# Scores in four PSUM banks instead of three, and the FFN's down products and the first tile's head transposes in fewer, longer groups

**Profiler page.** The page is one execution under the profiler, slowest core; times in us unless marked ns, Lnnn a source line. Parts: engine busy times, 40 slices in busy tenths (PEclk is TensorE's granted clock), DMA queues, the critical chain, the costliest instruction groups (busy, mean ns, idle before and its releaser), DMA issues.

```text
span 789.9 us, 17103 instructions
## 1 busy us (share of the span) xinstructions
PE 722.1 (91%) x4952; PEld 599.1 (76%) x4952; DVE 531.9 (67%) x1486; ACT 481.3 (61%) x1291; POOL 436.0 (55%) x592
## 2 busy tenths in 40 slices
PE   6988964999999999999999899999999999999967
PEld 5777753787878787878787777878787878787847
DVE  2798897286757575858575955757575757575732
ACT  2343622468585858585857684757575757585742
POOL 1433454465575656656565565748484747474722
PEclk9999985799999999999999999999999999999988
DMA  7444330451101010101010001010101010101000
GB/s 210 153 146 155 102 68 29 146 199 44 41 2 40 0 40 0 40 0 40 9 31 13 27 1 54 2 54 0 53 0 53 0 53 0 53 0 41 1 28 13
DMA packets 32786, 38.36 MB, mean 49 GB/s; under 512 B 8476, under 2 KB 22896, under 8 KB 32752
## 3 DMA queue, kind: packets, MB, share of 16 engines
q1 hardware_dynamic: 32752, 37.95, 15.1%
HBM read 29.55 MB, written 8.39 MB: 48 GB/s over the span
## 4 chain that ended last, share of the span: by engine, by line
PE 57%; issue 7%; DVE 7%; ACT 5%; POOL 4%; DMA 1%; ACTq 0%; SPq 0%; DVEq 0%; POOLq 0%
PE ps L423 34%; PE ps L625 4%; PE ps L584 3%; PE ps L611 3%; POOL pr L1389 3%; PE ps L602 2%; PE ps L596 2%; PE ps L629 2%; ACT pr L870 2%; PE ps L518 2%; PE ps L613 1%; PE ps L612 1%; PE ps L416 1%; DVE hT_lo L1140 1%; ACT hT_hi L909 1%
## 5 line engine op out<-in xcount | busy, mean ns | idle before, releaser
L1389 POOL TENSOR_SCALAR pr<-pr,rl 128x128 f32<-128x128 f32 (+1 forms) x256 | 107.7, 434 | 78.2 <-DVE rl L1173 77.5
L870 ACT ACTIVATE pr<-sm,mn 128x128 f32<-128x128 f32 (+1 forms) x256 | 113.6, 448 | 15.4 <-DVE mn L1167 14.6
L423 PE MATMUL ps<-hT_hi,w_hi 128*128 128x256 f32 (+1 forms) x352 | 105.4, 299 | 3.6 <-DVE hT_lo L1140 1.4
L1167 DVE CUSTOM_DVE_ANT_0 sm<-ps,wmask 128x128 f32<-128x128 f32 (+1 forms) x256 | 80.1, 355 | 35.0 <-PE ps L602 30.3
L423 PE MATMUL ps<-hT_hi,w_lo 128*128 128x256 f32 (+1 forms) x352 | 100.3, 285 | 0.0
L423 PE MATMUL ps<-hT_lo,w_hi 128*128 128x256 f32 (+1 forms) x352 | 99.4, 282 | 0.0
L1355 POOL TENSOR_TENSOR rn<-ss,nhalf 128x16 f32<-128x16 f32 x32 | 95.9, 2998 | 2.7
L830 ACT ACTIVATE sqb<-ps 128x512 f32<-128x512 f32 x64 | 37.9, 595 | 89.9 <-PE ps L423 83.6
L423 PE MATMUL ps<-wqkv_hi,yT_hi 128*128 128x512 f32 x192 | 80.1, 417 | 7.7 <-DVE arena L1012 5.1
L423 PE MATMUL ps<-wqkv_lo,yT_hi 128*128 128x512 f32 x192 | 77.2, 402 | 0.0
L423 PE MATMUL ps<-wqkv_hi,yT_lo 128*128 128x512 f32 x192 | 77.2, 402 | 0.0
(11 more groups left out here) (156 smaller groups left out, 2132.7 us busy)
## 6 DMA issues: line engine op xcount, KB each, us to landing
arena<-x SPq DMA_DIRECT2D x16, 256.0 KB, 3.6
ystream<-arena SPq DMA_DIRECT2D x16, 256.0 KB, 2.0
y_next<-ystream SPq DMA_DIRECT2D x16, 256.0 KB, 2.7
y_res<-ystream SPq DMA_DIRECT2D x16, 256.0 KB, 2.6
arena<-L_ffn_w SPq DMA_DIRECT2D x6, 640.0 KB
arena<-ctx SPq DMA_DIRECT2D x8, 256.0 KB, 3.9
arena<-mask_BxSxS_ik SPq DMA_DIRECT2D x8, 256.0 KB, 2.7
xmid<-arena SPq DMA_DIRECT2D x8, 256.0 KB, 2.0
```

Of the source, the lines that this page charges most:

```text
L423: last = mm(out, lhsT(a), rhs(b), start=(start and i == 0), stop=(stop and i == 2))
L870: A(pr[:, h % NS, a:b], sm[:, h % NS, a:b], ACT.Exp, bias=mn[:, h, t:t + 1], scale=-1.0, accum_out=ls[:, h, t:t + 1]).then_inc(e_done, 1)
L1167: V.tensor_tensor_reduce(sm[:, h % NS, a:b], bank(h % SB)[:, a:b], wmask[:, a:b], 1.0, -NEG, ALU.add, ALU.min, mn[:, h, t:t + 1]).then_inc ...
L1389: G.tensor_scalar(pr[:, h % NS, a:b], pr[:, h % NS, a:b], rl[:, h, t:t + 1], 1.0, ALU.mult, ALU.mult).then_inc(pn_done, 1)
```

**Old kernel.**

| | before |
|---|---|
| device time, three runs (us) | 794.18, 792.92, 789.53; median 792.92 |
| the profiled execution: time, span (us) | 791.66, 789.9 |
| TensorE busy (share of the span) | 722.1 us (91%) |
| VectorE, ScalarE, GpSimd busy | 67%, 61%, 55% |
| mean granted TensorE clock | 0.964 |
| share of the chain that ended last: TensorE | 57% |
| idle of TensorE before `tr_probs` (L611), all steps | 13.9 us, of which GpSimd's `normalise` ended 12.8 us |
| idle of ScalarE before `exps` (L870), all steps | 15.4 us, of which VectorE's `row_min` ended 14.6 us |

**Task.**

```python
def _layer(x, wqkv, qs, ksc, wo, lg, lb, w1, b1, w2, b2):
    h = shift_token(x)
    q, k, v = jnp.split(h @ wqkv, 3, axis=-1)          # 8 heads of 64
    q = l2norm(q) * qs
    k = l2norm(k) * ksc
    q, k = rotary_xpos(q, k)
    o = local_attention(q, k, v)                        # window 128: own block and the one before
    x = x + o @ wo
    h = shift_token(x)
    mu = h.mean(-1, keepdims=True)
    var = h.var(-1, keepdims=True)
    h = (h - mu) / jnp.sqrt(var + 1e-05) * lg + lb
    a, g = jnp.split(h @ w1 + b1, 2, axis=-1)
    x = x + (a * jax.nn.gelu(g, approximate=False)) @ w2 + b2
    return x
```

**Patch.**

- The scores of head h go to bank 0, 1, 2 or 6 (h modulo 4) instead of 0, 1 or 2 (h modulo 3). The fourth needs bank 6, so the weighted values of pairs 0, 1 and 2 now all go to bank 5 and those of pair 3 to bank 3; before they alternated between 5 and 6. `weighted(1)` and `weighted(2)` therefore wait for `low_oT` of the pair just before.
- TensorE's order: both transposes of the first tile follow `up(2)`; before, one stood ahead of it. Scores of pair 1 follow two down products instead of five, and nine are done before `tr_probs(0)` instead of seven; two more follow `tr_probs(3)`, and one `tr_probs(7)`. Scores of pair 2 follow `tr_probs(0)` (as the transposes of head 0 before), those of pair 3 `tr_probs(2)`, now ahead of `weighted(0)`.
- ScalarE's order: `heads_out(0)` and `(1)` stand ahead of `exps(5)` and `exps(7)`; before they stood behind `probs_T(3)` and `(5)`. `low_oT(0)` and `(1)` on VectorE move up by one head as well.

```diff
-    NS, SB = 4, 3
+    NS, SB = 4, 4
...
+        def scores_bank(h):
+            return bank((0, 1, 2, 6)[h % SB])
+
+        def output(pair):
+            return bank(3 if pair == PAIRS - 1 else 5)[:, 0:S]
...
                     elif 0 in parts:
-                        wait(pe, pT_done, HEADS * s)
+                        wait(pe, o_done, PAIRS * s)
...
                         if h >= SB:
                             pe.wait_ge(mn_done, T * (HEADS * s + h - SB + 1))
+                        elif h == SB - 1 and lf is not None:
+                            pe.wait_ge(u_raw, HC * s)
...
                 def weighted(pair):
 
-                    b = bank(5 + pair % 2)
+                    b = output(pair)
                     pe.wait_ge(pT_done, HEADS * s + 2 * pair + 2)
-                    if pair >= 2:
-                        pe.wait_ge(o_done, PAIRS * s + pair - 1)
-                    elif lf is not None:
+                    if 0 < pair < PAIRS - 1:
+                        pe.wait_ge(o_done, PAIRS * s + pair)
+                    elif pair == 0 and lf is not None:
                         pe.wait_ge(u_done, HC * s)
...
                 if F:
                     up(0)
                     up(1)
-                if A:
-                    tr_heads(0, 0)
                 if F:
                     up(2)
                 if A:
+                    tr_heads(0, 0)
                     tr_heads(0, 1)
...
                     scores_both(0)
-                    downs(5)
+                    downs(2)
+                    scores_own(1)
+                    scores_both(1)
+                    downs(9)
                     for h in range(HEADS + 1):
-                        if h in (0, 1, 3):
-                            scores_own((h + 3) // 2)
-                            scores_both((h + 3) // 2)
-                        if h == 0:
-                            downs(7)
                         if h < HEADS:
                             tr_probs(h)
+                        if h in (0, 2):
+                            scores_own(2 + h // 2)
+                            scores_both(2 + h // 2)
                         if isinstance(s, int) and s in (0, NB) and h == HEADS - 1:
                             bias_products(la)
-                        downs(min(10, 7 + (h + 1) // 2))
+                        downs({3: 11}.get(h, 0))
                         if h and h % 2 == 0 and h < HEADS:
                             weighted(h // 2 - 1)
...
                     high_u(0)
+                    gelu(2)
                 if la is not None:
                     queries_T()
-                if lf is not None:
-                    gelu(2)
-                if la is not None:
                     keys_T(0)
...
                     for h in range(HEADS):
+                        if h in (3, 5):
+                            heads_out((h - 3) // 2)
                         if h + 2 < HEADS:
                             exps(h + 2)
                         probs_T(h)
-                        if h >= 3 and h % 2:
-                            heads_out((h - 3) // 2)
+                        if h == HEADS - 1:
+                            heads_out(PAIRS - 2)
...
-                        if h >= 4 and h % 2 == 0:
-                            low_oT((h - 4) // 2)
+                        if h in (3, 5):
+                            low_oT((h - 3) // 2)
```

More of the change, by code:

```diff
@@ L513, in bias_products @@
                 pe.wait_ge(wb_in, 16 * WB_PARTS * (l + 1))
-                pe.wait_ge(mn_done, T * (HEADS * NB * l + HEADS - 2))
+                pe.wait_ge(mn_done, T * (HEADS * NB * l + HEADS - 1))
                 for c in range(HC):
@@ L593, in scores_own @@
                             pe.wait_ge(mn_done, T * (HEADS * s + h - SB + 1))
+                        elif h == SB - 1 and lf is not None:
+                            pe.wait_ge(u_raw, HC * s)
                     for h in (2 * pair, 2 * pair + 1):
                         r = slice(h % 2 * DH, h % 2 * DH + DH)
-                        mm(bank(h % SB)[:, 0:P], qT[r, pair, 0:P], kT[r, pair, 0:P], start=True, stop=True)
+                        mm(scores_bank(h)[:, 0:P], qT[r, pair, 0:P], kT[r, pair, 0:P], start=True, stop=True)
                 def scores_both(pair):
@@ L601, in scores_both @@
                         r = slice(h % 2 * DH, h % 2 * DH + DH)
-                        mm(bank(h % SB)[:, P:3 * P], qT[r, pair, P:S], kT[r, pair, :], start=True, stop=True)\
+                        mm(scores_bank(h)[:, P:3 * P], qT[r, pair, P:S], kT[r, pair, :], start=True, stop=True)\
                             .then_inc(s_mm2, 1)
@@ L880, in heads_out @@
                     wait(act, wo_mm, s)
-                    A(oT[0][:, pair, :], bank(5 + pair % 2)[:, 0:S], ACT.Copy).then_inc(o_high, 1)
+                    A(oT[0][:, pair, :], output(pair), ACT.Copy).then_inc(o_high, 1)
                 if isinstance(s, int) and s == NB:
@@ L1159, in low_oT @@
                     dve.wait_ge(o_high, PAIRS * s + pair + 1)
-                    V.tensor_tensor(oT[1][:, pair, :], bank(5 + pair % 2)[:, 0:S],
+                    V.tensor_tensor(oT[1][:, pair, :], output(pair),
                                     oT[0][:, pair, :].bitcast(F32), ALU.subtract).then_inc(o_done, 1)
@@ L1166, in row_min @@
                     for t, (a, b) in enumerate(((0, P), (P, 3 * P))):
-                        V.tensor_tensor_reduce(sm[:, h % NS, a:b], bank(h % SB)[:, a:b], wmask[:, a:b], 1.0,
+                        V.tensor_tensor_reduce(sm[:, h % NS, a:b], scores_bank(h)[:, a:b], wmask[:, a:b], 1.0,
                                                -NEG, ALU.add, ALU.min, mn[:, h, t:t + 1]).then_inc(mn_done, 1)
```

**Estimate beforehand.** TensorE's order was taken to set the time outside the heads' stage, ScalarE inside it. Losses of 0.3 and 0.2 us in each of 15 steps, 7 us, taken at 5, gave 798 us, range 789 to 805.

**Effect.** Slower: a run takes 1.0% more time than it did.

The changed kernel takes 799.2 us (median of 4 runs, 798.59 to 800.87) against 792.43 us (4 runs, 789.53 to 794.18): the ratio is 1.0101, with a 95% interval of 1.0077 to 1.0125. It is slower by about 1%.

The account below looks back on a forecast made before the run.

Parts of the forecast that it names:

- `up(2)`'s new wait for `gated(0)`: Up products on TensorE: `up(2)` can start at about 539.95 instead of 539.65, a new wait of 0.3 us per step.
- The step that failed: Heads' stage: ScalarE's gains and losses by the last head come to 0.2 us net lost per step.
- ScalarE's wait ahead of `exps(2)`: Heads' stage: nearly all of the 0.42 us wait goes, with pair 1's scores three down products earlier.
- made ScalarE wait 0.19 us for them: Heads' stage: two more down products (0.7 us) push `tr_probs(0)` to about 551.6, so `probs_T(0)` loses the gain again.
- `heads_out(0)` waited 0.30 us: Heads' stage: ScalarE waits some 0.3 us, as `weighted(0)` now comes after pair 3's scores, which hold TensorE 0.86 us.
- fewer changes between kinds of matmul: TensorE: 0.1 to 0.2 us saved on such changes, already counted in the 0.2 us net of the heads' stage.
- The strongest way to the other side: Heads' stage: closing most of TensorE's 1.2 us gaps gains 0.7 us per step against 0.3 lost, giving 786 us.

**Why the prediction was right, and which of its terms missed.**

The prediction was 798 us with a range of 789 to 805 and slower as the likeliest outcome; 799.2 us against 792.43 was measured, a ratio of 1.0101 (1.0077 to 1.0125). The profiled executions differ by 6.9 us: 8.4 us more in the 15 steps and 0.4 us behind them, 1.9 us less ahead of them.

**The main cause is `up(2)`'s new wait for `gated(0)`**: 0.41 us in each of twelve steps. In the other three steps the time of the up products changed by less: by 0.09 us in the first step, and by 0.09 and -0.58 us in two at the change of layers, of which the last had run at a lower clock before. So over all 15 steps they took 4.4 us more, over half of the 8.4 us, and not the 6.2 us of 15 times 0.41. The prediction read it from two rows: the transposes of q that stood ahead of `up(2)` filled TensorE for 0.36 us while VectorE was still at `gated(0)`, which empties the bank that `up(2)` writes. With them moved behind, `up(2)` came too early. In the trace after, from 200 to 780 us, TensorE waited for VectorE's line of `gated` 14 times, 5.5 us in all, and before once, 0.4 us. Three runs bear it out. With only these transposes moved, the kernel before took 798.69 us against 791.29, and a step in the middle of either layer became 0.41 us longer. With only them put back, the changed kernel took 795.15 us and a first-layer step 38.81 us, as before the change (38.80). And with TensorE's changed order kept, but half of the VectorE operation ahead of `gated(0)` left out, the wait was gone, the first-layer step took 38.80 us, and the time was 793.58 us.

**Its size** was put at 0.3 us and is 0.41. The wait was 0.3 us. The first matmul behind it held TensorE for 0.23 us, where with the wait taken away it held it for 0.12; the prediction did not count this.

**The step that failed: 0.2 us net in the heads' stage.** The pieces were right in kind. ScalarE's wait ahead of `exps(2)` shrank from 0.42 to 0.22 us, the transposes of head 0 came later and made ScalarE wait 0.19 us for them, and `heads_out(0)` waited 0.30 us for weighted values that now stand behind a group of scores. The last head's transposes came 0.36 us later. But from the first scores to the last weighted values the stage took 15.77 us before and after in the middle steps: one down product less stands behind the last transposes, and that gave the 0.36 us back to TensorE. The prediction followed the delay to the last head and did not look at what was left to fill the time behind it. With `weighted(0)` ahead of pair 3's scores, which takes ScalarE's 0.30 us away, a step became only 0.15 us shorter, and the time, 801.2 us, no shorter. The 0.1 to 0.2 us that the prediction set against it, for fewer changes between kinds of matmul, was not measured by itself.

**What it did not foresee: 0.38 us in front of `wo`, in the second layer only.** The delay of the last head comes out again on VectorE. Its list has `low_oT(2)`, two additions of the FFN's end (0.68 and 0.75 us), then `low_oT(3)`, on which the last pair of `wo` depends. All of them moved with `low_oT(2)`. Against a step with no wait there (38.80 us), each middle step of the second layer lost 0.27 us to this place before and 0.65 us after; the difference is the 0.38 us. The Trainium skill, "PSUM — Partial Sum Buffer", section "Engine vs sequencer instructions", says that ScalarE, VectorE and GpSimd take their instructions strictly first in, first out; the trace agrees: `low_oT(3)`'s input from ScalarE was ready at 605.41 us (605.03 + 0.38), and it started at 606.14, as the addition ahead of it came to its end (605.47 + 0.75 = 606.22). With `low_oT(3)` put ahead of the second addition, on top of the transposes put back, a second-layer step fell from 39.45 to 38.80 us and the time from 795.15 to 790.57 us (against 791.24 for the kernel before, ratio 0.9986, interval 0.9972 to 0.9999).

**What it also left out: the change of layers.** There the bias products of the second layer, 44 matmuls of one column, took 5.85 us against 4.90 before, and the granted clock from 478 to 486 us was 0.57 against 0.81. That step became 1.7 us longer; the next became 1.1 us shorter, since before it had a second stretch of low clock (0.83 from 490 to 500 us, 1.00 after). Whether the change of order brings this about is open. In one trace of each kernel, the three steps there took 130.3 to 130.8 us in the three with the transposes in their old place and 131.7 to 133.7 us in the four with them moved, 132.0 us among them where the wait for `gated(0)` was gone.

**The sum.** Predicted were 0.5 us in each of 15 steps, which makes 7.5 us (the prediction wrote 7) and was taken at 5. Measured were 0.40 us in a middle step of the first layer and 0.79 us in one of the second, 0.7 us in the first step and 0.7 in the last, and 1.0 us over the three at the change of layers: 8.4 us over all 15, against which the profiled execution started its first FFN step 1.9 us earlier. So the predicted total was near the measured one partly by luck, by misses that offset each other: nothing in the heads' stage of a middle step where 0.2 us was expected, and 0.38 us in front of `wo` where nothing was; 1.0 us at the change of layers, which it did not count, against 1.9 us won at the start. That start goes with the clock: from 100 to 160 us the granted clock was 0.69 before and 0.74 after. Why it was so is open, and no run ties it to the fourth bank. Over the profiled kernels the first FFN step started anywhere from 160.8 to 166.5 us, at 161.7 and 162.7 us with three banks and at 160.8 and 163.4 us in two of those with four.

**The strongest way to the other side**, earlier scores and fewer switches closing TensorE's gaps, did not happen. The fourth bank let pair 1's scores start earlier, but two more down products ahead of the first head's transposes took that back, and from then on ScalarE and GpSimd set the pace as before. Fewer groups of down products and of transposes by themselves gave nothing that could be seen: a first-layer step took 38.81 us with only the transposes put back, and 38.80 us with the changed order whole but the wait taken away, against 38.80 us before the change.

**What to carry to other kernels.**

A small group of other work between two products on the busiest engine may be what covers a bank's release; before merging groups, compare when the release ends on the other engine with when the product would now start. A delay must be followed to the next thing that depends on it, not only to the end of the stage: here the busiest engine got it back through a shorter filler, and another engine's list brought it out in front of a later product. Where an in-order list holds an operation that the next product needs behind one that nobody waits for yet, swap them: here that was worth 0.65 us in each middle step of the second layer.

**What the runs showed of the hardware.**

TensorE pays for a wait beyond the wait: the distance from the first matmul of 128x256 behind it to the next was 0.22 to 0.23 us, and 0.12 us between those that follow. A long first matmul is no sign of a wait by itself, though: behind the eight transposes, with no wait, it held TensorE for 0.20 us (584.00 to 584.20).

Before the first FFN step the clock differs between executions, and so does the time. Windows of 100 to 126 and 126 to 160 us, before and then after (the number ahead of the DMA share is the granted clock):

```profile
100.00:126.00 26.00, 17.11 (x64) 13.63 (x64) 24.00 (x46) 6.15 (x13) 13.73 (x12) 0.74 0.24 49
126.00:160.00 34.00, 25.71 (x149) 19.27 (x149) 13.61 (x59) 15.23 (x51) 13.44 (x24) 0.65 0.28 94
```

```profile
100.00:126.00 26.00, 15.80 (x68) 12.72 (x68) 23.42 (x45) 6.46 (x14) 13.53 (x12) 0.82 0.22 48
126.00:160.00 34.00, 25.23 (x162) 19.55 (x159) 14.23 (x60) 15.99 (x52) 14.12 (x23) 0.69 0.29 94
```

A mean between 0.5 and 1 is a mixture of the two levels, 1.2 and 2.4 GHz. TensorE had been busy for only 15.8 to 17.1 of 26 us in the first of these windows. In the middle steps of both layers, with TensorE busy 90% and more, full clock was granted, so that they could be compared to 0.05 us while whole executions differ by 2 to 5 us. At the change of layers it fell to the lower level again: from 478 to 486 us the mean was 0.81 before and 0.57 after, with TensorE busy for all of the 8 us. Ahead of it TensorE had worked on 44 matmuls of one column each, for 4.90 us before and 5.85 us after.
